# Attention followed by eight experts on one core: the stretch between the two rebuilt (weight loads, their split, the last rows, the rings)

## The diff under test

- Weight loads: SyncE issues experts 0 and 1, 4 and 5, 2 and 3 in tiles 59, 60 and 61, ahead of those tiles' stores, and 6 and 7 in tile 63; before, 0, 1, 2, 4, 5 together in tile 59 after its store, 6 and 7 in tile 62, and 3 after the last store.
- Split: GpSimd's share (1.5 experts' low parts) goes to VectorE in tiles 62 and 63; ScalarE's high parts are spread over tiles 61 to 63 and the second stage; VectorE makes the low parts of 6, 7 and 3 inside the first products.
- The last tile's rows are normalised by VectorE (`last_y_rstd`, `last_y_normalise`) instead of ScalarE. Stores of quarters and of rows have semaphores of their own; the quarters' store goes first, and the gather of quarters waits for it alone. A block's positions are read before that wait, and one block ahead later on.
- TensorE runs 64 matmuls of 128x128 (`WARM`), whose product nobody reads, after its last projection.
- Second stage: six product banks (those of `pS` too), split rows in rings of three, sums in a ring of six, and the sum of product j is added in VectorE's turn j + 3. The second transpose still comes ahead of the first low part of the rows.
- The buffers move so that experts 3 and 2 come free earlier. The branch for longer masks, which these inputs don't take, is adapted in the same way and left out below.

```diff
+        row_stack.close()
+        X2 = 3
+        WARM = 64
+        x2_hi = sb("x2_hi", [P, X2, DM], F32R)
+        x2_lo = sb("x2_lo", [P, X2, DM], F32R)
+        sb("rest_of_rows", [P, 2 + 2 + 2 * DM])
         wf_hl = sb("wf_hl", [P, NE, 2 * KC * DM], F32R)
-        FIRST_FREE, LATER_FREE, LAST_FREE = (0, 1, 2, 4, 5), (6, 7), (3,)
+        FIRST_FREE, LATER_FREE = (0, 1, 4, 5, 2, 3), (6, 7)
         wf_loaded = [sem(f"wf_loaded_{t}") for t in range(NE)]
         wf_hi_ready = sem("wf_hi_ready")
-        HIGH_ORDER = (0, 1, 2, 4, 5, 6, 7, 3)
-        wf_lo_pool = sem("wf_lo_pool")
-        wf_lo_dve = sem("wf_lo_dve")
+        HIGH_ORDER = (0, 1, 4, 5, 2, 6, 7, 3)
         wf_lo_ready = sem("wf_lo_ready")
...
-        def load_expert(sp, t):
-            sp.dma_start(part_of(t, 1).bitcast(F32).rearrange("p (c n) -> p c n", c=KC),
+        def load_expert(eng, t):
+            eng.dma_start(part_of(t, 1).bitcast(F32).rearrange("p (c n) -> p c n", c=KC),
                          wf[t].rearrange("(c p) n -> p c n", p=P)).then_inc(wf_loaded[t], 16)
...
-        def store_rows(sp, rows, batch, half, ring):
-            sp.dma_start(y_rows[rows, :], y_biased[:, ring, :]).then_inc(y_stored[ring], 16)
+        def store_quarters(sp, batch, half, ring):
             dst = x_quarters.rearrange("(i b) s f -> b s i f", i=KC)
...
                          dst[batch, half * P:(half + 1) * P].rearrange("a s i f -> (a s) i f"),
-                         y_normal[:, ring, :].rearrange("p (i f) -> p i f", i=KC)).then_inc(y_stored[ring], 16)
+                         y_normal[:, ring, :].rearrange("p (i f) -> p i f", i=KC)).then_inc(quarters_stored[ring], 16)
+        def store_rows(sp, rows, ring):
+            sp.dma_start(y_rows[rows, :], y_biased[:, ring, :]).then_inc(y_stored[ring], 16)
...
             def store_y(t):
+                if t < h.tiles - 1:
+                    sp.wait_ge(y_normal_ready, t + 1)
+                else:
+                    sp.wait_ge(last_y_normal_ready, 1)
+                store_quarters(sp, t // 2, t % 2, t % 2)
                 sp.wait_ge(y_biased_ready, t + 1)
-                sp.wait_ge(y_normal_ready, t + 1)
-                store_rows(sp, slice(t * P, (t + 1) * P), t // 2, t % 2, t % 2)
+                store_rows(sp, slice(t * P, (t + 1) * P), t % 2)
...
                         load_x(t + 6)
+                    if t == h.tiles - 5:
+                        sp.wait_ge(kt_done, h.groups)
+                        sp.wait_ge(q_done, KC * h.groups)
+                        sp.wait_ge(v_done, h.groups)
+                    if h.tiles - 5 <= t < h.tiles - 2:
+                        k = 2 * (t - h.tiles + 5)
+                        load_expert_set(sp, FIRST_FREE[k:k + 2])
+                    if t == h.tiles - 1:
+                        sp.wait_ge(s_done, h.tiles)
+                        sp.wait_ge(s_drained, h.tiles)
+                        load_expert_set(sp, LATER_FREE)
                     if t >= 2:
...
                         copy_positions(sp)
-                    if t == h.tiles - 5:
-                        sp.wait_ge(kt_done, h.groups)
-                        sp.wait_ge(q_done, KC * h.groups)
-                        sp.wait_ge(v_done, h.groups)
-                        load_expert_set(sp, FIRST_FREE)
-                    if t == h.tiles - 2:
-                        sp.wait_ge(s_done, h.tiles)
-                        sp.wait_ge(s_drained, h.tiles)
-                        load_expert_set(sp, LATER_FREE)
                 store_y(h.tiles - 2)
                 store_y(h.tiles - 1)
-                load_expert_set(sp, LAST_FREE)
-                for b in range(2):
-                    sp.wait_ge(y_stored[b], 32 * h.tiles // 2)
...
+            def last_y_rstd(t):
+                y, m = y_sb[:, t % 2, :], h.y_mom[:, t % 2, :]
+                pool.wait_ge(y_mom_ready, t + 1)
+                pool.tensor_scalar(m[:, 1:2], m[:, 1:2], EPS, None, ALU.add).then_inc(last_y_var_ready, 1)
+                pool.wait_ge(last_y_var_ready, 1)
+                pool.tensor_tensor(y[:, DM + 1:DM + 2], m[:, 1:2], neg_half[:], ALU.pow).then_inc(last_y_ready, 1)
             def add_bias(t):
-                wait(pool, y_stored[t % 2], 32 * (t // 2))
+                wait(pool, y_stored[t % 2], 16 * (t // 2))
                 pool.tensor_tensor(y_biased[:, t % 2, :], y_sb[:, t % 2, 0:DM], bias_at[:, t % 2, :], ALU.add)\
...
                         order_positions(pool)
-                    if t == h.tiles - 2:
-                        for c in range(KC):
-                            ins = expert_low(pool, 0, c, c)
-                        ins.then_inc(wf_lo_pool, 1)
-                expert_low(pool, 1, 0, 0)
-                expert_low(pool, 1, 1, 1).then_inc(wf_lo_pool, 1)
                 y_rstd(h.tiles - 2)
                 add_bias(h.tiles - 2)
-                y_rstd(h.tiles - 1)
+                last_y_rstd(h.tiles - 1)
                 add_bias(h.tiles - 1)
...
                         exps(1)
+                    if t == h.tiles - 3:
+                        expert_high(act, 0)
                     if t == h.tiles - 2:
-                        expert_high(act, 0)
-                    if t == h.tiles - 1:
-                        expert_high(act, 2)
+                        expert_high(act, 1)
                     if q == 1 and g + 2 < h.groups:
...
                         y_normalise(t - 2)
-                    if t == h.tiles - 2:
-                        expert_high(act, 1)
+                expert_high(act, 4)
+                expert_high(act, 5)
                 y_normalise(h.tiles - 2)
-                expert_high(act, 4)
-                y_normalise(h.tiles - 1)
-                for t in (5, 6, 7, 3):
-                    expert_high(act, t)
+                act.wait_ge(op_done, h.tiles)
+                expert_high(act, 2)
...
+            def last_y_normalise(t):
+                y, m = y_sb[:, t % 2, :], h.y_mom[:, t % 2, :]
+                dve.wait_ge(last_y_ready, 1)
+                wait(dve, quarters_stored[t % 2], 16 * (t // 2))
+                dve.tensor_scalar(y_normal[:, t % 2, :], y[:, 0:DM], m[:, 0:1], y[:, DM + 1:DM + 2], ALU.subtract, ALU.mult)\
+                    .then_inc(last_y_normal_ready, 1)
...
                         row_sums(t + 1)
+                    if t == h.tiles - 2:
+                        expert_low(dve, 0, 0, 1)
                     if t + 2 < h.tiles:
...
                         moments(t + 3)
-                expert_low(dve, 1, 2, 3).then_inc(wf_lo_dve, 1)
+                    if t == h.tiles - 2:
+                        expert_low(dve, 0, 2, 3)
+                        expert_low(dve, 1, 0, 1)
+                expert_low(dve, 1, 2, 3)
                 residual(h.tiles - 1)
                 y_moments(h.tiles - 1)
-                dve.wait_ge(y_ready, h.tiles)
-                expert_low(dve, 2).then_inc(wf_lo_dve, 1)
+                last_y_normalise(h.tiles - 1)
+                expert_low(dve, 4)
+                expert_low(dve, 5)
...
                 project_o(h.tiles - 1)
+                for n in range(WARM):
+                    pe.matmul(pT[:, 0, 0:P], ones[:], ident[:], start=True, stop=True)
...
         x2t = sb("x2t", [P, 2, DM])
-        x2_hi = sb("x2_hi", [P, 2, DM], F32R)
-        x2_lo = sb("x2_lo", [P, 2, DM], F32R)
-        y2 = sb("y2", [P, 3, DM])
+        y2 = sb("y2", [P, R, DM])
...
         y2_ready = sem("y2_ready")
-        scattered = [sem(f"scattered_{r}") for r in range(3)]
-        def gather_quarters(eng, j, quarters):
+        scattered = [sem(f"scattered_{r}") for r in range(R)]
+        def product_bank(r):
+            return pA[:, r, :] if r < 2 else pS[:, (r - 2) // 2, (r % 2) * 512:(r % 2) * 512 + 512]
+        def positions(eng, j):
+            _, at = nc.values_load_multi_w_load_instructions(
+                position_of[0:1, j, 0:PB], engines=[eng.engine], min_val=0, max_val=S - 1,
+                skip_runtime_bounds_check_because="a position comes from a one-hot product with the numbers 0 to 255")
+            return at
+        def gather_quarters(eng, j, at):
...
             wait(eng, x2t_ready, j + 1 - R)
-            _, at = nc.values_load_multi_w_load_instructions(
-                position_of[0:1, j, quarters.start:quarters.stop], engines=[eng.engine], min_val=0, max_val=S - 1,
-                skip_runtime_bounds_check_because="a position comes from a one-hot product with the numbers 0 to 255")
-            for s, n in zip(at, quarters):
+            for n, s in enumerate(at):
                 eng.dma_start(xq[:, r, n * P:(n + 1) * P],
...
             sp.wait_ge(positions_known, 1)
+            at = positions(sp, 0)
+            for b in range(2):
+                sp.wait_ge(quarters_stored[b], 16 * SHORT.tiles // 2)
             for j in range(NR):
-                gather_quarters(sp, j, range(PB))
+                gather_quarters(sp, j, at)
+                if j + 1 < NR:
```

(110 more changed lines are left out.)

## The computation

```python
def _mha(Q, K, V, Wq, Wk, Wv, Wo, padding_mask, attention_mask):   # 16 heads of 32
    q = (Q @ Wq.T).reshape(n, s, 16, 32).transpose(0, 2, 1, 3)
    k = (K @ Wk.T).reshape(n, s, 16, 32).transpose(0, 2, 1, 3)
    v = (V @ Wv.T).reshape(n, s, 16, 32).transpose(0, 2, 1, 3)
    scores = einsum('nhqd,nhkd->nhqk', q, k) / sqrt(32)             # both masks applied, softmax, NaN -> 0
    ...
    return out @ Wo.T

def _ffn(x, tile_sigs, W, b):                 # 8 experts, W (8, 512, 512), b (8, 512)
    idx = argmax(pe @ sign(tile_sigs).T, axis=-1)                   # one expert for each position 0..255
    y_all = einsum('bsd,tod->bsto', x, W) + b
    return y_all[..., idx, :]                                       # the chosen expert's row

# x, ctx: (32, 256, 512) float32
x = x + _mha(_layernorm(x), ctx, ctx, ...)
x = x + _ffn(_layernorm(x), tile_sigs, W, b)
```

## Baseline

| what | value |
|---|---|
| time, median of 3 (lowest to highest) | 919.0 us (918.14 to 921.62) |
| the profiled execution: time, span | 918.8 us, 917.0 us |
| busy PE, DVE, POOL, ACT | 871.8 (95%), 727.4 (79%), 640.3 (70%), 432.5 us (47%) |
| L1710 (the products), three forms | 560 matmuls with `x_hi` at 396 ns, 280 with `x_lo` at 394 ns |
| L1710's idle time before it | 16.7 us, until ACT `x_hi` L1651 |

### Its profile

How to read it: one execution, slowest core, us unless ns; L and a number is a source line. 1 busy time by engine, 2 the same in 40 slices (tenths; PEclk the granted TensorE clock), 3 DMA queues, 4 the chain that set the end, 5 groups by cost and what they waited for, 6 DMA issues and landing times.

```text
span 917.0 us, 16909 instructions
## 1 busy us (share of the span) xinstructions
PE 871.8 (95%) x5416; PEld 701.0 (76%) x5417; DVE 727.4 (79%) x1028; ACT 432.5 (47%) x761; POOL 640.3 (70%) x833
## 2 busy tenths in 40 slices
PE   5999999999999999999999999999972899999997
PEld 4777888878888788887888788888752688888885
DVE  5999888787878888787888888778985777777774
ACT  5655555555556555554556455564546122222221
POOL 3688767595768668686768678586467477777774
PEclk9999999999999999999999999999997699999998
DMA  9512432434242432424242533423187799999993
GB/s 341 200 36 62 135 112 87 130 100 131 70 128 85 147 108 91 129 89 143 70 128 70 157 92 112 129 74 96 57 293 248 211 287 289 291 280 290 284 290 102
DMA packets 123124, 141.59 MB, mean 154 GB/s; under 512 B 16129, under 2 KB 89377, under 8 KB 120993
## 3 DMA queue, kind: packets, MB, share of 16 engines
q1 hardware_dynamic: 111296, 104.69, 36.8%
q0 software_dynamic: 11360, 35.66, 11.9%
q10 hardware_dynamic: 384, 0.21, 0.1%
HBM read 90.18 MB, written 51.90 MB: 155 GB/s over the span
## 4 chain that ended last, share of the span: by engine, by line
PE 87%; DVE 6%; POOL 2%; DMA 1%; issue 1%; ACT 1%; SPq 1%; ACTq 0%; DVEq 0%; POOLq 0%
PE pS L1429 27%; PE pA L1710 21%; PE pA L1429 19%; PE pS L1487 7%; PE pA L1510 6%; PE pT L1498 5%; PE pS L1455 1%; POOL wf_hl L310 1%; DVE s L1281 1%; DVE row L1277 1%; DVE s L1272 1%; DVE row L1287 1%; POOL y_biased L1045 0%; DMA xq<-x_scratch 0%; DMA wk_raw<-in_wk 0%
## 5 line engine op out<-in xcount | busy, mean ns | idle before, releaser
L1710 PE MATMUL pA<-wf_hl,x_hi 128*128 x560 | 141.8, 396 | 16.7 <-ACT x_hi L1651 16.7
L1272 DVE TENSOR_TENSOR s<-pS,bias 128x1024 f32<-128x1024 f32 x64 | 77.8, 1216 | 81.2 <-PE pS L1487 77.9
L1710 PEld LDWEIGHTS pA<-wf_hl,x_hi 128*128 128x128 f32 x560 | 107.2, 192 | 39.8 <-issue 17.2
L1060 POOL TENSOR_TENSOR s<-s,row 128x1024 f32<-128x1024 f32 x64 | 121.8, 1903 | 2.5 <-DVE row L1292 2.5
L1176 ACT CAST ot_hi<-pA 128x512 fp32r<-128x512 f32 x64 | 37.6, 588 | 177.6 <-PE pA L1510 177.6
L1036 POOL TENSOR_SCALAR y_mom<-y_mom 128x1 f32<-128x1 f32 x64 | 13.8, 216 | 148.2 <-DVE y_mom L1312 146.7
L1651 ACT CAST x_hi<-x2t 128x512 fp32r<-128x512 f32 x70 | 43.5, 621 | 151.6 <-PE pA L1710 142.3
L1429 PE MATMUL pA<-wo_hi,ot_hi 128*128 128x512 f32 x256 | 108.9, 425 | 5.9 <-DVE ot_lo L1296 5.9
L1281 DVE SCALAR_TENSOR_TENSOR s<-row,s 128x1024 f32<-128x1024 f32 x64 | 106.5, 1664 | 2.2
L1429 PE MATMUL pS<-xt_hi,wq_hi 128*128 128x512 f32 x256 | 105.1, 410 | 2.3 <-DVE wq_lo L1332 2.3
L1429 PE MATMUL pA<-wo_lo,ot_hi 128*128 128x512 f32 x256 | 101.5, 396 | 0.0
(11 more groups left out here) (126 smaller groups left out, 1920.1 us busy)
## 6 DMA issues: line engine op xcount, KB each, us to landing
xq<-x_scratch SPq DMA_DIRECT2D x280, 64.0 KB
xt_raw<-in_x_t SPq DMA_DIRECT2D x16, 1024.0 KB, 6.9
x<-in_x SPq DMA_DIRECT2D x64, 256.0 KB, 3.3
y_scratch<-y_biased SPq DMA_DIRECT2D x64, 256.0 KB, 2.1
x_scratch<-y_normal SPq DMA_DIRECT2D x64, 256.0 KB, 2.8
wf_hl<-in_wf SPq DMA_DIRECT2D x8, 1024.0 KB, 9.7
ctx_raw<-in_ctx_t SPq DMA_DIRECT2D x32, 128.0 KB, 3.0
mask_early<-in_mask SPq DMA_DIRECT2D x1, 1536.0 KB, 11.3
```

Of the source, the lines that this page charges most:

```text
L1060: pool.tensor_tensor(p, p, h.row[:, t % h.c, 3, :].unsqueeze(2).broadcast_to([P, H, BK]), ALU.mult)\
L1272: dve.tensor_tensor(h.s_sb[:, t % h.c, :].rearrange("p (h k) -> p h k", h=H), pS[:, 0, :].rearrange("p (h k) -> p h k", h=H), h.bias[:, t ...
L1710: return pe.matmul(pA[:, r % 2, :], rows[:, r % 2, c * P:(c + 1) * P], w, start=first, stop=last)
```

## A guess before measuring

The prediction took a chain of stores, gathers and VectorE turns, not TensorE, to bound the seam. The fourth product's end, 5.4 us earlier, gave 919.0 - 5.4 = 913.6 us; it predicted 913.5 us, range 909.5 to 917.5.

## Timing with the edit

The kernel needs nearly the same time, 0.21% more.

The changed kernel takes 920.76 us (918.35 to 925.47) beside 919.71 us for the kernel before: ratio 1.0021, interval 1.0013 to 1.003, so slower by 0.2%, about 2 us (the two medians lie 1.1 us apart). The profiled execution took 920.4 us, span 918.6 us. The prediction was 913.5 us, with a range that ended at 917.5.

The account below looks back on a forecast made before the run.

Parts of the forecast that it names:

- The step that failed: Second stage from the fifth product on: TensorE runs gapless, one product per 2.72 us, and nothing in the change shortens that.
- The seam: Between attention and products: the fourth product ends near 725.3 us against 730.7, so 5.4 us gained.
- The chain: At the seam, stores, gathers and VectorE turns are the bound, not TensorE.
- The first gather: At the seam: store about 2 us earlier, plus about another 1 us from reading positions ahead of the wait.
- the last store of quarters: Last tile before the gathers: with low splits off GpSimd and VectorE scaling, the store comes about 2 us earlier.
- positions read ahead: Before the gathers: reading positions ahead of the wait saves about another 1 us.
- The second block: At the seam: its quarters should land near 711.2 us.
- the first low part of rows: VectorE at the seam: comes near 712.5 us instead of 718, 6 us earlier.
- The idle matmuls: 64 matmuls before the first products: should keep the clock up, 0.50 before, but shorten little with VectorE as the bound.
- The other side: First products at 5.4 us each through a falling clock, last tiles 2 us later: near 920 us; slower by over 0.5%: 0.06.
- within 0.5% of the kernel before: Whole kernel: the outcome of a time within 0.5% of the kernel before, chance 0.33.

## Review

### Why the prediction was wrong

**The main cause.** The changed kernel is 0.2% slower because it puts the split rows of the second stage at a multiple of 64 bytes in SBUF, while the weights stay at 32 past one. Each of the 840 matmuls then comes 233 ns after the last instead of 227, and a product takes 2.80 us instead of 2.72. From the fifth product on, where TensorE never waits, this cost 5.3 us, more than the 3.9 us by which the rebuilt seam, the stretch between the attention and the products, had brought that product forward. It is shown from both sides: in the changed kernel, 32 bytes put ahead of these rows brought a product back to 2.72 us and the time from 920.76 to 917.97 us (ratio to the kernel before from 1.0021 to 0.9978); in the kernel before, the same 32 bytes alone made it 2.80 us and 924.84 us, 5.6 us more. The six product banks, the ring of three and the later sums cost TensorE nothing per product: with them in place and the rows moved, a product took 2.72 us.

**The step that failed.** The prediction held that behind the fifth product TensorE runs one product per 2.72 us without a gap, that nothing in the change shortens that, and that so the gain is what the fifth product's start moves. That anything could lengthen it was put at nothing without a reason: the rings only had to keep up. It measured 5.3 us. They do keep up: TensorE has no idle time there. But the period of a busy engine was taken as fixed, though the change moved one of its operands. This was legible ahead: the attention's output projection, with operands at 0 and 32 modulo 64, ran at 232 ns a matmul, and the projections of `xt`, both at 32, at 227 ns, at the same granted clock of 1.00.

**The seam: right mechanism, 5.4 us forecast, 3.9 measured.** The fifth product started at 726.73 us instead of 730.66. The chain was as told: stores, gathers, VectorE's turns. The first gather was issued 3.2 us earlier, and 3 were forecast, but this agreement is luck: the last store of quarters went out 3.3 us earlier where 2 were forecast, and of the 1 us for positions read ahead nothing was left, as 5.0 us passed from that store to the first gather, 4.9 before. The second block was transposed at 712.73 us, where its quarters were expected at 711.2; the first low part of rows began at 713.36 us instead of 717.92 (4.6 us earlier, 6 forecast), and the fifth product started at 726.73, not 725.3. What was not seen: SyncE stood at the last store of biased rows, since GpSimd's addition took 3.10 us instead of 1.09, now that VectorE's low part was started ahead of it. With that store put on ScalarE's queue (and the rows moved by 32 bytes) 3.25 us passed from store to gather, and the kernel took 914.62 us against 917.97 with the rows moved alone.

The 3.9 us rest on one profile of each kernel. The ratios of the timed runs say what the change is worth without the address: 0.2%, 2.0 us (0.6 to 3.4), with the rows at 32 past a multiple of 64 in both kernels, and 0.45%, 4.1 us, with the rows at a multiple in both. In the first comparison the profile of the changed kernel lost 1.3 us to GpSimd's queued scatters behind the last sum.

**The idle matmuls.** The forecast said that they keep the clock up and shorten little. The granted clock was 1.00 at 700 to 710 us, where it was 0.53 before, but 3.24 us passed between the last of them and the first product, and at 710 to 720 us the clock was 0.83 and the first eight matmuls still took 3.29 us. Without them, and with the rows moved, the kernel took 914.66 us instead of 917.97. So they are no help here; a trace shows 1.0 us of that difference in the seam, the rest is not settled. With the last rows' store on ScalarE's queue they are even what TensorE waits behind: the rows were ready, and the first product came 2.97 us after the last idle matmul. Leaving them out of that kernel was not tried.

**The other side.** The prediction's way to a loss was a falling clock and delayed last tiles. The last projection ended 0.7 us earlier than before, and the second and third products took 2.80 us each, so that only the first one met a lower clock. The time of 920.76 us lies near the 920 that this path was to end at, and within 0.5% of the kernel before, which had a chance of 0.33; that is luck, since the path was another one and the prediction has no word of it.

**Rivals.** The Trainium skill, page "TensorE: Matmul & The Clock Gate", section "A second HAM failure mode: psum-queue depth-cycling", tells of a kernel that cycled through PSUM banks with short idle gaps of TensorE between its groups of matmuls, and lost time to a clock that kept changing. Here the six banks went round, with the rows moved, at 2.72 us a product, without a gap and at a granted clock of 1.00, so it is not this case. That the rows moved to another region of SBUF is not it either: the 32 bytes changed the product's time in both regions.

### What to carry to other kernels

When a change moves an operand of a bound TensorE stage, compare the start-to-start distance of its matmuls in both traces, even where the engine shows no idle time and the same clock; 6 ns on each of 840 matmuls outweighed the whole work on the seam. Print the start addresses of the built program, and for matmuls like these let the stationary and the moving operand start alike modulo 64 bytes. Do not let a queue that feeds the critical chain wait for an addition that it doesn't need, and test idle matmuls by leaving them out.

### What the runs showed of the hardware

The distance between back-to-back matmuls (128 rows, 512 columns, float32r, granted clock 1.00) depends on where both operands start in SBUF:

| stationary / moving, modulo 64 | what | ns apart |
|---|---|---|
| 32 / 32 | products before; projections with `xt` | 227; 227 |
| 0 / 32 | products after; output projection | 233; 232 |
| 0 / 0 | products and projections with `xt`, all from the weights on moved by 32 bytes | 229; 228 |
| 32 / 0 | output projection, same kernel | 232 |

The weight loads took 188 ns in the traces of before and after alike, so the time is not seen in them. Only shifts of 32 bytes were tried; what other offsets do, and what in the chip makes the difference, is open. The Trainium skill, page "SBUF — State Buffer", section "Operand start alignment", asks for a multiple of the element size and says of itself that it is about legality and timed nothing; all addresses here keep that rule, and the traces show that speed needs more.

That the likeness of the two starts is the rule for the output projection too was not tried: it was unlike in every kernel here.

GpSimd's addition of 128x512 and VectorE's subtractions on the weights hold each other up, and whichever starts first goes on undisturbed. VectorE's timeline of the changed kernel, with GpSimd's addition at 698.71 us for 3.10 us:

```profile
698.57 2.28 DVE L319 TENSOR_TENSOR wf_hl<-wf_hl 128x2048 fp32r<-128x2048 f32 x1
```

```profile
700.77 3.18 DVE L319 TENSOR_TENSOR wf_hl<-wf_hl 128x2048 fp32r<-128x2048 f32 x1
```

The first subtraction took its usual 2.28 us, and the addition, started 0.14 us behind it, ended 0.96 us after it; the second took 0.9 us more, about the addition's own time. In the kernel before the addition started 0.08 us ahead and took 1.09 us, and the subtraction 3.17. The Trainium skill, page "SBUF — State Buffer", section "SBUF: two separate sides", names ports that GpSimd and VectorE share, and says that whichever instruction starts first has them for its whole length while the other blocks; these rows agree with it.
